# Scatter pass of a graph kernel: destinations counted once per tile of 25, by reductions on VectorE

**Profiler page.** The page is one execution under the profiler, slowest core; times in us unless marked ns, Lnnn a source line. Parts: engine busy times, 40 slices in busy tenths (PEclk is TensorE's granted clock), DMA queues, the critical chain, the costliest instruction groups (busy, mean ns, idle before and its releaser), DMA issues.

```text
span 19425.2 us, 125997 instructions
## 1 busy us (share of the span) xinstructions
PE 4717.6 (24%) x20680; PEld 3707.4 (19%) x20680; DVE 7179.2 (37%) x16418; ACT 952.7 (5%) x4299; POOL 13115.2 (68%) x13050
## 2 busy tenths in 40 slices
PE   3212222121666666666510000000032000000002
PEld 2100000000566565656410000000021000000001
DVE  5444444443343333334331111111124444444444
ACT  0000000000000000000000000000011000000000
POOL 4666666667666666666657777777755666666664
PEclk7555555555555555555555555555566555555555
DMA  2222222221333333333211111111123333333332
GB/s 70 77 70 68 68 68 69 67 69 52 91 92 93 92 93 92 93 93 93 71 39 47 47 47 47 47 47 45 47 84 122 96 97 95 95 96 97 97 95 54
DMA packets 1464891, 1467.48 MB, mean 76 GB/s; under 512 B 727294, under 2 KB 1226453, under 8 KB 1464696
## 3 DMA queue, kind: packets, MB, share of 16 engines
q1 hardware_dynamic: 1029864, 830.47, 14.1%
q0 software_dynamic: 416960, 533.81, 11.5%
q10 hardware_dynamic: 18000, 102.41, 1.3%
HBM read 863.05 MB, written 602.69 MB: 75 GB/s over the span
## 4 chain that ended last, share of the span: by engine, by line
issue 30%; POOL 20%; another core or an unknown queue 18%; DVE 17%; PE 9%; DVEq 3%; DMA 2%; SPq 0%; ACT 0%; POOLq 0%; ACTq 0%
POOL gat L646 19%; PE pair L1013 3%; DVE oh_lo L1303 2%; DVE prod L1315 2%; DVE oh_hi L1305 2%; PE bank L1002 1%; DMA gat<-tab_t,gi 1%; DVE run_sb L1708 1%; DVE ag_idx L1319 1%; DVE cur L1400 1%; DVE ar L1731 1%; PE bank L1004 1%; PE bank L990 1%; DVE run_sb L1740 1%
## 5 line engine op out<-in xcount | busy, mean ns | idle before, releaser
L603 POOL DMA_INDIRECT perm<-at,ag_idx x3125 | 3139.1, 1005 | 1583.1 <-issue 922.9
L646 POOL DMA_INDIRECT gat<-tab_b,gi x3125 | 3124.4, 1000 | 1585.7 <-issue 985.4
L646 POOL DMA_INDIRECT gat<-tab_x,gi x3125 | 3295.2, 1054 | 1198.0 <-issue 1196.1
L646 POOL DMA_INDIRECT gat<-tab_t,gi x3125 | 3029.6, 969 | 1371.3 <-issue 909.7
L1034 PE MATMUL pair<-ident,tails 128*64 128x128 f32 (+1 forms) x20 | 4.9, 421 | 8795.2 <-DVE tails L1483 4423.6
L1013 PE MATMUL pair<-blk,ohb 128*128 128x65 f32 x7500 | 1766.1, 422 | 7.0 <-DVE ohb L1425 6.9
L1593 DVE TENSOR_TENSOR run_sb<-p,gat 128x320 f32<-128x320 f32 x625 | 315.0, 504 | 3701.9 <-DMA gat<-tab_x,gi 3691.6
L1034 PEld LDWEIGHTS pair<-ident,tails 128*64 128x64 f32 (+1 forms) x20 | 3.1, 169 | 8796.9 <-DVE tails L1483 4424.4
L1013 PEld LDWEIGHTS pair<-blk,ohb 128*128 128x128 f32 x7500 | 1646.1, 329 | 83.0 <-DVE ohb L1425 9.0
L963 PE MATMUL bank<-oh_s,lo_bf 128*128 128x490 bf16 x625 | 368.3, 589 | 3224.5 <-DVE prod L1315 2610.2
L1299 DVE TENSOR_TENSOR oh_s<-iota_bf,st_sh 128x490 bf16<-128x490 bf16 x625 | 418.2, 669 | 1801.6 <-remote 1425.2
(11 more groups left out here) (298 smaller groups left out, 9862.8 us busy)
## 6 DMA issues: line engine op xcount, KB each, us to landing
edge<-start_rows SPq DMA_DIRECT2D x250, 800.0 KB
run<-run_sb SPq DMA_DIRECT2D x250, 800.0 KB
blk<-perm SPq DMA_DIRECT2D x750, 165.0 KB
run<-run_sb SPq DMA_DIRECT2D x125, 900.0 KB
at<-in_edge_attr SPq DMA_DIRECT2D x625, 160.0 KB
start_rows<-zeros ACTq DMA_DIRECT2D x125, 800.0 KB
tab_t<-trow SPq DMA_DIRECT2D x98, 512.0 KB
perm<-at,ag_idx POOLq DMA_INDIRECT x3125
```

Of the source, the lines that this page charges most:

```text
L603: pool.indirect_dma_start(perm_d, rows(perm_d, ag_idx[tp][:, k, s:s + 1]), at[tp][:, s, k, :], None).then_inc(a_sc[tp], 16)
L646: pool.indirect_dma_start(gat[:, k, s, 0:width], None, table, rows(table, gi[tp][:, s, k:k + 1])).then_inc(g_in[k], 16)
```

**Starting point.**

| What | Value |
|---|---|
| median of 3 runs | 19416.71 us |
| profiled execution, its own time | 19426.96 us |
| its span | 19425.2 us |
| PE (TensorE) busy | 4717.6 us (24%) |
| DVE (VectorE) busy | 7179.2 us (37%) |
| ACT (ScalarE) busy | 952.7 us (5%) |
| POOL (GpSimd) busy | 13115.2 us (68%) |
| scatters, line 603 | 3125, 3139.1 us busy, 1583.1 us idle before |
| granted TensorE clock, mean | 0.512 |

**Task.**

```python
def _L0_gnn_ref(x, edge_index, W1, b1, W2, b2):
    src = edge_index[0]
    dst = edge_index[1]
    x_i = x[dst]
    x_j = x[src]
    edge_features = jnp.concatenate([x_i, x_j - x_i], axis=-1)
    h = jax.nn.relu(edge_features @ W1 + b1)
    edge_messages = h @ W2 + b2
    out = jax.ops.segment_max(edge_messages, dst, num_segments=x.shape[0])
...
def _L1_gnn_ref(x, edge_index, edge_attr, u, batch, W1, b1, W2, b2):
...
    sums = jax.ops.segment_sum(edge_attr, src, num_segments=n_nodes)
    cnt = jax.ops.segment_sum(jnp.ones((edge_attr.shape[0],), edge_attr.dtype), src, num_segments=n_nodes)
    v_e = sums / jnp.maximum(cnt, 1.0)[:, None]
...
def _L2_gnn_ref(feature, src, dst, W_gc, b_gc, W_lin, b_lin):
    msg_sum = jax.ops.segment_sum(feature[src], dst, num_segments=N)
    deg = jax.ops.segment_sum(jnp.ones_like(src, dtype=feature.dtype), dst, num_segments=N)
...
x = _layernorm(x + _L0_gnn_ref(x, edge_index, L0_gnn_W1, L0_gnn_b1, L0_gnn_W2, L0_gnn_b2), axis=-1)
...
```

**Modification.** The destinations are no longer counted in each step. A tile's 25 are now 25 consecutive sorted ones of a partition, which mostly lie in one tile of 128 nodes. Per tile, `tile_keys` takes the node tile of the partition's first one (`hi_f`), compares it with 0 to 97 (`oh_hi`, one row per partition) and subtracts its first node from all 25 (`key`). In each step `oh_lo` compares five keys with 0 to 127, and a reduction adds the five comparisons (`parts`); one more reduction adds the five parts to `per_lo`, and one product per tile adds them to `hist`. Destinations of the 25 that lie in a later node tile match no key. They are counted apart: during the pass the group of 25 that crosses each node tile's edge is found and fetched by two indirect loads, its members beyond the edge are counted, and one product adds them at the end. The loops of GpSimd and VectorE are split to place this work. `oh_lo` has one buffer where it had two. The activations that staged the destinations' parts, and their shifts and casts before the pass, are left out.

```diff
 KEY = F + 2
 PER = 6
 GRP, CHUNK = 5, 125
+HSTEPS = 2 * KS + 3
 HIS, LOS = 13, 8
 LN_EPS = 1e-5
 FAR = 1.0e30
...
         s_hb = sb("s_hb", [P, SUB, CL + KS], BF16, A)
-        d_hi = sb("d_hi", [P, SUB, CL + KS], U8, A)
-        d_lo = sb("d_lo", [P, SUB, CL + KS], U8, A)
+        dst_k = sb("dst_k", [P, SUB * CL], I32, A)
+        hi_f = sb("hi_f", [P, T], F32, A)
+        low_f = sb("low_f", [P, T], F32, A)
+        hi_i = low_f[:].bitcast(I32)
+        key = [sb(f"key{i}", [P, COLS], BF16, A) for i in range(2)]
+        oh_hi = [sb(f"oh_hi{i}", [P, NT], BF16, A) for i in range(2)]
+        parts = sb("parts", [P, KS, P], BF16, A)
+        per_lo = [sb(f"per_lo{i}", [P, P], BF16, A) for i in range(2)]
+        tile_i = sb("tile_i", [P, 1], I32, A)
+        tile_f = sb("tile_f", [P, 1], F32, A)
+        x_row = lo_of[:, 0:CL].bitcast(I32)
+        x_f = sb("x_f", [P, 5], F32, A)
+        x_chain = sb("x_chain", [P, 1], I32, A)
+        x_group = sb("x_group", [P, 1], I32, A)
+        x_ids = sb("x_ids", [P, COLS], I32, A)
+        x_key = sb("x_key", [P, COLS], BF16, A)
+        x_lo = sb("x_lo", [P, P], BF16, A)
         zeros = sb("zeros", [P, COLS * F], F32, A)
         at = [sb(f"at{i}", [P, SUB, KS, KEY], F32, A) for i in range(2)]
         st_sh = [sb(f"st_sh{i}", [P, SUB, KS], BF16, A) for i in range(2)]
-        st_dh = [sb(f"st_dh{i}", [P, SUB, KS], BF16, A) for i in range(2)]
...
 
             return nc.Fori(*bounds, engines=(eng.engine,), hint_back_edge=True)
 
-        def with_products(eng, body, products):
+        def with_products(eng, body, products, between=()):
 
             for t in range(2):
                 body(t, t, t == 0)
                 products(t, t)
-            for first, last, more in ((2, NBAT - 1, True), (NBAT, T - 2, False)):
-                with loop(eng, first, last, 2) as t:
+            with loop(eng, 2, NBAT - 1, 2) as t:
+                for i in range(2):
+                    body(t + i, i, False)
+                    products(t + i, i)
+            first = NBAT
+            for upto, step in [*between, (T - 1, None)]:
+                with loop(eng, first, upto - 1, 2) as t:
                     for i in range(2):
                         body(t + i, i, False)
-                        if more:
-                            products(t + i, i)
+                if step:
+                    step()
+                first = upto
             body(T - 1, 0, False)
 
         def each_iteration(eng, body):
...
                         pool.indirect_dma_start(
                             perm_d, rows(perm_d, ag_idx[tp][:, k, s:s + 1]), at[tp][:, s, k, :], None
                             ).then_inc(a_sc[tp], 16)
-            each_iteration(pool, scatter)
+
+            def scatters(first, last):
+                with loop(pool, first, last, 2) as t:
+                    scatter(t, 1, False)
+                    scatter(t + 1, 0, False)
+
+            scatter(0, 0, True)
+            scatters(1, X_CHAINS)
+            pool.wait_ge(wprep, 6)
+            pool.indirect_dma_start(x_row, None, dst_chains, rows(dst_chains, x_chain[:, 0:1])).then_inc(fr, 16)
+            scatters(X_CHAINS, X_GROUPS)
+            pool.wait_ge(wprep, 7)
+            pool.indirect_dma_start(x_ids[:], None, dst_groups, rows(dst_groups, x_group[:, 0:1])).then_inc(fr, 16)
+            scatters(X_GROUPS, T - 1)
 
             def first_of_chains(table, table_ready, ready):
                 pool.wait_ge(table_ready, ready)
...
             def stage_a(t, tp):
                 cs = bass.ds(t * KS, KS)
                 act.activation(st_sh[tp][:], s_hb[:, :, cs], ACT.Copy).then_inc(a_st, 1)
-                act.activation(st_dh[tp][:], d_hi[:, :, cs], ACT.Copy).then_inc(a_st, 1)
-                act.activation(st_dl[tp][:], d_lo[:, :, cs], ACT.Copy).then_inc(a_st, 1)
 
             def key_column(t, tp):
                 act.activation(at[tp][:, :, :, AGW], src_i[:, :, bass.ds(t * KS, KS)], ACT.Copy).then_inc(a_col, 1)
...
             pe.matmul(acc, ones[0:1, :], flat(base[0:1]), start=True, stop=False, skip_group_check=True
                       ).then_inc(a_init, 1)
 
+            def tile_counts(t, tp):
+                pe.wait_ge(a_od, t * HSTEPS + HSTEPS)
+                pe.matmul(hist, per_lo[tp][:], oh_hi[tp][:], start=False, stop=False, skip_group_check=True).then_inc(a_red, 1)
+
             def phase_a(t, tp, first):
                 for k in range(KS):
                     n, q = t * KS + k, (tp + k) % 2
                     pe.wait_ge(a_oh, n + 1)
                     pe.matmul(acc, up_bf[:], flat(oh_s[q][:]), start=False, stop=False, skip_group_check=True
                               ).then_inc(a_pos, 1)
-                    pe.wait_ge(a_od, n * 2 + 2)
-                    for s in range(SUB):
-                        last = pe.matmul(hist, oh_lo[q][:, s, :], oh_hi[q][:, s, :], start=False, stop=False,
-                                         skip_group_check=True)
-                    last.then_inc(a_red, 1)
+                    if k == 2 and not first:
+                        tile_counts(t - 1, 1 - tp)
                     pe.wait_ge(a_prod, n + 1)
                     pe.matmul(acc, lo_bf[:], flat(oh_s[q][:]), start=False, stop=False, skip_group_check=True
                               ).then_inc(a_adv, 1)
             with_products(pe, phase_a, products)
+            tile_counts(T - 1, 0)
+            pe.wait_ge(wprep, 8)
+            pe.matmul(hist, x_lo[0:NT, :], idn_bf[0:NT, 0:NT], start=False, stop=False, skip_group_check=True)
             pe.matmul(hist, zero_bf[:], zero_bf[:, 0:NT], start=False, stop=True,
                       skip_group_check=True).then_inc(a_hist, 1)
 
...
                         ALU.mult))
             token().then_inc(a_cnt, 1)
             v.wait_ge(ids_in, 32)
-            part(d_hi, dst_i, 7, None, ALU.logical_shift_right)
+            link(TS(hi_i, dst_k[:].rearrange("p (t c) -> p t c", c=COLS)[:, :, 0], 7, None, ALU.logical_shift_right))
+            link(v.tensor_copy(hi_f[:], hi_i))
+            link(TS(low_f[:], hi_f[:], float(P), None, ALU.mult))
             v.wait_ge(a_sum, 1)
             link(v.tensor_copy(cntp[:], bank[0][:, 0:SUB * NT].rearrange("p (s h) -> p s h", s=SUB)))
             link(v.tensor_reduce(ends[:, 0, :], cntp[:].rearrange("p s h -> p h s"), AX, ALU.add))
...
             for s in range(1, SUB):
                 link(TT(base[:, s, :], base[:, s - 1, :], cntp[:, s - 1, :], ALU.add))
             token().then_inc(a_base, 1)
-            link(TS(part_i[:], dst_i[:], 127, None, ALU.bitwise_and))
-            v.tensor_copy(d_lo[:, :, 0:CL], part_i[:]).then_inc(prep, 1)
+            token().then_inc(prep, 1)
 
             def heads_of_chains():
                 v.wait_ge(ids_in, 32)
...
                 TT(c_1[:], bank[1][0:F, 0:1], b1_1[:], ALU.add).then_inc(wprep2, 1)
                 link(v.tensor_copy(fj[:], pair[0][:, 0:NC]))
                 TS(fjp[:], fj[:], 1.0, FAR, ALU.subtract, ALU.mult).then_inc(wprep, 1)
+                v.wait_ge(prep_m, 4)
+                link(TS(x_less, pair[0][:, 0:NC], tile_f[:, 0:1], None, ALU.is_lt))
+                link(v.tensor_reduce(x_f[:, 0:1], x_less, AX, ALU.add))
+                link(TS(x_f[:, 1:2], x_f[:, 0:1], -1.0, 0.0, ALU.add, ALU.max))
+                v.tensor_copy(x_chain[:], x_f[:, 1:2]).then_inc(wprep, 1)
+
+            def boundary_groups():
+
+                v.wait_ge(fr, 16)
+                link(TS(x_less[:, 0:CL], x_row, tile_f[:, 0:1], None, ALU.is_lt))
+                link(v.tensor_reduce(x_f[:, 2:3], x_less[:, 0:CL], AX, ALU.add))
+                link(TS(x_f[:, 3:4], x_f[:, 2:3], -(COLS - 1) / 2.0, 1.0 / COLS, ALU.add, ALU.mult))
+                link(v.tensor_copy(x_group[:], x_f[:, 3:4]))
+                link(v.tensor_copy(x_f[:, 3:4], x_group[:]))
+                link(v.scalar_tensor_tensor(x_f[:, 3:4], x_f[:, 1:2], float(CL // COLS), x_f[:, 3:4], ALU.mult, ALU.add))
+                link(TS(x_f[:, 3:4], x_f[:, 3:4], float(E // COLS - 1), None, ALU.min))
+                v.tensor_copy(x_group[:], x_f[:, 3:4]).then_inc(wprep, 1)
+
+            def boundary_counts():
+
+                v.wait_ge(fr, 32)
+                link(TS(x_key[:], x_ids[:], tile_f[:, 0:1], None, ALU.subtract))
+                link(TS(x_f[:, 4:5], x_key[:, 0:1], 0.0, None, ALU.is_lt))
+                with nc.allow_low_precision(reason="whole numbers up to five"):
+                    for k in range(KS):
+                        link(TT(oh_lo[:], spread_mid(iota_bf[:], SUB), spread(x_key[:, k * SUB:(k + 1) * SUB], P),
+                                ALU.is_equal))
+                        link(v.tensor_reduce(parts[:, k, :], oh_lo[:].rearrange("p c l -> p l c"), AX, ALU.add))
+                link(v.tensor_reduce(x_sum, parts[:].rearrange("p k l -> p l k"), AX, ALU.add))
+                TS(x_lo[:], x_sum, x_f[:, 4:5], None, ALU.mult).then_inc(wprep, 1)
 
             def side_rows(b, i):
```

(86 more changed lines are left out.)

**Estimate beforehand.** VectorE's progress between its gaps, not GpSimd alone and not TensorE, was taken to set the scatter pass's pace. Half of its 4.8 us more per tile, 2.4 us times 125 tiles, adds 300 us: 19,700 us, range 19,150 to 20,050.

**After the run.** New time over old: 0.9931, so faster.

The changed kernel takes 19293.19 us (median of 8 runs, 19257.4 to 19298.2) against 19420.34 us before (8 runs): a ratio of 0.9931, 95% interval [0.9921, 0.9942]. It is 0.7% faster where 1.5% slower was forecast. On another chip, where the kernel before takes 19613.83 us, the changed one gives 0.9905 [0.9888, 0.9921].

What follows compares the result with a forecast made beforehand.

Steps and rivals of the forecast that it cites:

- Step 1: Scatter pass, TensorE: the small products, of which the change removes 24 of 25 per tile, are off the path.
- Step 2: Scatter pass, VectorE: six added reductions of 1.3 us, five comparisons fewer; 22.2 us per tile, 4.8 more.
- Step 3: Scatter pass: gaps shrink when GpSimd runs dry, so half of VectorE's added work counts: 2.4 us times 125 tiles, +300 us.
- Step 4: Scatter pass: added reductions avoid GpSimd collisions, cover TensorE wait; GpSimd loses 3.95 us wait per tile; about 18,950 us; faster 0.28.

**Why the prediction was wrong.**

**The main cause.** The forecast was 1.5% slower, since it priced VectorE's added work and took TensorE to be off the path; the kernel became 0.7% faster. The pass had waited for TensorE's completions. In the kernel before, 35% of the recorded completions of the product that advances the ranks came more than 2 us after its start, a quarter of all 7.9 us or more, so that VectorE stood idle 1358 us of 3200 before its next comparison and GpSimd waited 660 us of the pass for positions. The change takes 24 of 35 products per tile from TensorE (25 small ones become one). After it all recorded ones of these completions are prompt, the idle time before the comparison is 44 us, and GpSimd's wait is 330 us. The kernel before with only four fifths of its small products left out gained 0.89% (interval 0.72 to 1.05%), as much as the whole change (0.69% on one chip, 0.95% on another). With products put back into the changed kernel the late completions returned (35%, 917 us of idle time) and a gain of 0.51% (0.35 to 0.68%) was left. On the same chip the nearest kernel without those products, the changed one with shortened reductions, gained 1.01%. So the products removed are the cause that the runs support, for about half of the gain: 101 us of 200. What keeps the other half when the products are back is not shown; the change also drops two small activations per tile and, in each step, VectorE's wait for the counting products, and no run took these alone.

**Step 1, "the products are off the path": failed.** It was read from TensorE's busy time and from rows that show the product for 0.59 us. A matmul's end is modelled in these rows. The update of its semaphore, 8.4 us after the start in the case looked at, was not, and VectorE waits for it: of the 1343 us in its gaps of over 1 us before the next comparison, 1073 us end within 0.12 us after such an update. The Trainium skill, in "Perfetto Trace Analysis", section "Per-instruction lifecycle: what the profiler-reported window actually captures", says that the spread of a semaphore's update lies outside the profiled window. The trace agrees: the row ends at 2008.76 us, the update stands at 2016.546 us.

**Step 2, the size of VectorE's added work: right.** The forecast had 22.2 us per tile after the change, with 1.3 us per reduction; measured were 21.9 us and 1.22 us. It left out VectorE's small instructions, of which the trace now shows 987 us of 3200 in pieces of 0.5 us or more.

**Step 3, "half of that passes into the time" (2.4 us per tile, 300 us): failed.** With the reductions cut from 1.22 us to 0.21 us the changed kernel gained 1.01% (0.85 to 1.18%), against 0.95% uncut on another chip: nothing measurable passes through. VectorE needs 21.9 us of the 31.5 us that GpSimd needs for a tile at the least (25 scatters at 1.26 us), so the added work fits into time in which VectorE would wait. The same amount of work is not free in every kernel, though: 4.1 us more per tile, added to a kernel with all 35 products, cost the 1.75% that the kernel had.

**Step 4, the way to the other side: right in direction, too large.** The forecast gave a faster kernel 28%: the gaps go, since the added reductions do not collide with GpSimd and cover the wait for TensorE, and GpSimd loses its wait of 3.95 us per tile, for about 18,950 us. The gaps before the comparison did go. But GpSimd's wait only halved (660 to 330 us), and 16 us came back behind the pass, where GpSimd waits 19.4 us for node tables instead of 3.4 us. The cover was not the reason here: with the reduction moved ahead of the positions, so that it covers nothing, the changed kernel still had 0.9899 of the time before.

**What the change leaves.** Moving only one 0.66 us comparison of VectorE behind the positions of the step before, with all products kept, gained 1.75%: 1 of 453 recorded completions was late, GpSimd waited for no position between 1200 and 4400 us, and VectorE waited only for landed scatters. The change gets a good half of that (0.95 to 1.01% on chips of like speed; the reordering was not timed on the chip where the change gained 0.69%). Its VectorE queue has more waits and register arithmetic for their thresholds, and these run slowly: between 1200 and 4400 us, 1314 of its 2602 small instructions take 0.5 us or more, 987 us together, and in the kernel before none of 1276 does. That their number makes them slow is not shown, and one run speaks against it: with products put back, none of 2498 takes 0.5 us, and it is TensorE's completions that are late again. It looks as if the change moves the slowness from TensorE's completions to VectorE's own small instructions. In the reordered kernel three more waits per step in the source, seen in the trace as one more instruction of 21 to 50 ns, were enough to bring the 1355 us of gaps back and leave 0.26% of the 1.75%.

**TensorE's clock was not it.** The mean granted clock rose from 0.512 to 0.753 with the change, and between 1200 and 4400 us from 0.50 to 1.00, the higher of its two levels (2.4 instead of 1.2 GHz). But the reordered kernel gained 1.75% at 0.513, the changed kernel with products put back had 35% late completions at 0.756, and one kernel took the same time at 0.757 and at 0.515.

**What stays open** is what holds the completions back. They are late with 35 products per tile in the old order, late by less with 15, prompt with 35 in the new order, and late again when VectorE gets either more waits or more work. It looks like two modes of the pass and small loads that tip it. In the slow mode other engines suffer too: of SyncE's 1099 small instructions between 1200 and 4400 us 624 take over 0.5 us before the change, about 0.7 us each, and none of 1162 in the reordered kernel. By this sign the changed kernel, with 665 of 1153, never left the slow mode. That points at something that several engines share, but no run isolates it. The Trainium skill, in "VectorE: DVE Perf Modes", section "The TRN2 errata — SBUF-src ops pay a fixed extra latency per instruction", warns that a high rate of semaphore increments on completion from one engine can deadlock another and advises to space them. A deadlock was not seen here, and no run varied the rate of increments alone; the products that brought the lateness back increment nothing, and the reordered kernel has the increments of the kernel before with prompt completions. "NOTIFIC — the notification-queue block" of the Trainium skill, section "7.1 Overflow: three behaviours, one of which stalls the engine", says that the block that takes the records has a setting in which it stalls its producers when its ring is full. Which setting was on, no trace shows. All executions timed here were recorded with span and clock, so no run here can show or rule this out. Records do go missing: between 1200 and 4400 us the trace holds 9445 semaphore updates before the change and 39136 in the reordered kernel.

**What to carry to other kernels.**

When an engine stands idle before an operation with a releaser that the profile cannot name, look up which semaphore it waits for, and compare the update's time with the producer's start before calling the producer idle. Try the order of the waiter's work before rewriting it: with one comparison of 0.66 us put in front of the wait for a 0.6 us product, this pass gained 1.75%. Do not count on such cover, though: with the 1.22 us reduction in front of the same wait and 25 products per tile, VectorE still stood idle 917 us of 3200. In a pass that GpSimd feeds with back-to-back indirect transfers, a change of a few small instructions per step can be worth more than its busy time, in either direction, so price it by a run and not by a sum.

**What the runs showed of the hardware.**

- A product whose row is 0.59 us long can complete, by its semaphore, 8 to 16 us after its start while GpSimd issues indirect scatters at 1.26 us each; in an otherwise equal kernel with another order on VectorE 452 of 453 recorded ones between 600 and 4300 us complete within 2 us.
- Small instructions of a queue (register arithmetic, waits, branches) can take about 0.7 us each instead of some 15 to 60 ns: over half of SyncE's in the kernel before (624 of 1099) and half of VectorE's in the changed kernel (1314 of 2602), but none of SyncE's 1162 and one of VectorE's 1353, a wait, in the reordered one.
- A reduction of 640 bf16 numbers to 128 sums took 1.22 us where the five numbers of a sum lie 128 apart, and 0.81 us where the same number is read five times. So in this pair the price that the forecast put on each sum belongs to how the numbers lie.
- Two chips differed by 0.9% for the same kernel (19,420 and 19,597 us), and the change by 0.69% against 0.95%.
